# A transformer layer on eight cores: the second norm's transposes move to another PSUM bank, and GpSimd's gathers are placed anew among the gate products

## The chip, the cores and the metric

The kernel is one program that runs on all 8 cores of one Trainium2 chip. The 64 batch entries are split, 8 to a core; no core talks to another. The metric is the device time in microseconds (us) of the slowest core. Times inside a core are counted from the start of its span.

## The reference

For each entry, with 256 tokens of 256 channels, the layer computes a gated cross attention and then a gated mixture of experts:

```python
x = x + tanh(g_xattn) * attention(ctx, layernorm(x), ctx, mask, ...)   # 16 heads of 16, 120 keys, causal mask
x = x + tanh(g_ffn)   * experts(layernorm(x), w_router, w_fc, w_gate, w_proj)
# attention: softmax(q k^T / 4) v, with projections and biases for q, k, v and the output
# experts: softmax over 16 logits, the best two experts of each token, at most 32 tokens an expert,
#          silu(x w_gate) * (x w_fc), times w_proj; a token's result is the sum of its two experts'
#          rows, each weighed with its probability
```

## The kernel before

Every engine has its own queue, and the order in each queue is written out by hand; between engines there are semaphores, one for each kind of step, on which a queue waits for a step by its name and the number of the entry.

The first part is a loop of steps b = 0 to 7, one an entry (the names in quotes are functions on TensorE unless said otherwise). While entry b's attention is computed, the projections of entry b + 1 and the tail of entry b - 1 are laid between. On TensorE a step has this order: row maxima of the scores in four pairs ("maxima", L1203 and L1207), between them the turning of the next entry's normed input ("turn_inputs", L1136), the turning of the heads of the entry before (L1257, L1264), the key and value projection (L1153), the query projection (L1160), the output projection of the entry before ("attend", L1271). Then "shifts" (L1216), the scores (L1232, L1233), and the part that the change touches: "turn_normed" of entry b - 1 (four transposes of the second norm's rows, L1279), "turn_k" of entry b + 1 (L1173), "values(b, 0)" (L1248), "turn_q" of entry b + 1, first half (L1185), "values(b, 1)" (L1248), "turn_q", second half (L1185). The router's logits for four entries together follow "turn_k" in step 4 ("logits", L1288).

PSUM has eight banks: two named in, two max, two score, two out. "turn_normed" writes a bank that `norm_bank` gives: before the change the first out bank for every entry but entry 6, which uses the first in bank. ScalarE copies that bank into SBUF ("norm_turned", L545, step name x2T), after the eight exponentials of the step (L518) and before its half of "turn_k" (L525, L526), the copy of the values (L536) and the copies of the turned queries (L531). "values(b, 0)" writes the first out bank too, so TensorE waits there for the copy. The first in bank is used in a step by "turn_inputs", then by the key and value projection, which VectorE reads (the step named v), and then by "turn_q". VectorE takes the maxima (L738), the norms (L706), the low halves, and the routing.

The second part works on the experts in two groups of four entries. "dispatch" (L1337) gathers the tokens of each expert by products with one-hot matrices, "hidden" (L1354, eight units of two experts, steps gf0 to gf7) makes the gate and linear products, ScalarE takes tanh of the gates (L575), VectorE the products (L947, L949), "outputs" (L1384, steps pj0 and pj1 an entry) multiplies with w_proj. The results of entries 0 to 4 are written to DRAM by the SP queue and come back by token through GpSimd: "gather(n)" issues four indirect DMAs (L404) into rows that VectorE adds ("add_rows", L974). Entries 5 to 7 are brought back by products ("collect", L1395) with matrices that VectorE makes ("taken", L931) and GpSimd weighs ("weigh", L391), and VectorE closes them ("final", L982). Stores are issued by SP and ScalarE.

Of the kernel before, what the change touches and what calls it, by code (L numbers as in the profile page):

```python
# [33 lines left out]
B, T, C, S2, H = ROWS // CORES, 256, 256, 120, 16  # L34
# [7 lines left out]
GROUPS = B // GB  # L42
# [10 lines left out]
LAST = B - 1  # L53
GATHERED = 5
# [17 lines left out]
def build(nc, x, ctx_in, mask, g_x, g_f, Wk, bk, Wq, bq, Wv, bv, Wo, bo, w_r, w_fc, w_gate, w_proj,  # L72
          c_ident, c_upper, c_causal, c_iota, c_first, c_shift, out):
    st = ExitStack()
    with st:
# [118 lines left out]
              for f in ("in", "max", "score", "out")}  # L194
        score_banks = ps["score"] + ps["max"]
        rank_bank = (ps["in"][1], ps["score"][0])
        norm_bank = lambda b: ps["in"][0] if b == LAST - 1 else ps["out"][0]
        slot_banks = (ps["in"], ps["max"])
        hidden_banks = ps["score"] + ps["in"]
        collect_banks = ps["in"] + ps["score"][:1]  # L200
# [22 lines left out]
        dve_v = steps("dve_v", "v")  # L223
# [105 lines left out]
        def _(gp):  # L329
# [57 lines left out]
            def weigh(m):  # L387

                gp.wait_ge(dve_x.sem, dve_x.upto("take", m))
                for t in range(TT):  # L390
                    ins = nc.gpsimd.tensor_tensor(comb[m][:, t], comb[m][:, t], pk[:, t, GB - COLLECTED + m, :].unsqueeze(2)  # L391
                                                  .broadcast_to([P, E, CAP]), ALU.mult)
                ins.then_inc(gps_m.sem, 1)
# [62 lines left out]
            gp.wait_ge(pe_m.sem, pe_m.upto(f"ds{GB - 1}{CC - 1}", GROUPS - 1))  # L456
            gather(1)
            weigh(1)
            weigh(2)
            gp.wait_ge(pe_m.sem, pe_m.upto("gf4", GROUPS - 1))  # L460
            gather(2)
            gp.wait_ge(pe_m.sem, pe_m.upto("gf7", GROUPS - 1))
            gather(3)
            gather(GB)

        @block.scalar
# [648 lines left out]
        def _(pe):  # L1115
# [61 lines left out]
            def turn_q(b, t):  # L1177
                pe.wait_ge(dve_a.sem, dve_a.upto(f"qlo{t}", b))
                if b:
                    pe.wait_ge(dve_v.sem, dve_v.upto("v", b))  # L1180
                for f in range(2):
                    if t:
                        pe.wait_ge(act_a.sem, act_a.upto(f"qT0{'ab'[f]}", b))
                    for g in range(4):
                        ins = tr(ps["in"][f][:, g * P:(g + 1) * P].bitcast(F32R),  # L1185
                                 flat(qcat[:, t])[:, (4 * f + g) * P:(4 * f + g + 1) * P], ident_r[:, :])
                    ins.then_inc(pe_a.sem, 1)
# [48 lines left out]
            def values(b, f):  # L1236

                for g in (2 * f, 2 * f + 1):
                    bank = ps["out"][f]
                    if g == 0 and 1 <= b < LAST:  # L1240
                        pe.wait_ge(act_d.sem, act_d.upto("x2T", b - 1))
                    if g == 2 and b >= 1:
                        pe.wait_ge(dve_d.sem, dve_d.upto("x1", b - 1))
                    if g == 2 and b == GB:
                        pe.wait_ge(dve_gl.sem, dve_gl.upto("glog", 0))
                    pe.wait_ge(act_s.sem, act_s.upto(f"e{2 * g + 1}", b))
                    for j in range(4):
                        ins = mm(bank[32 * j:32 * (j + 1), (g % 2) * T:(g % 2 + 1) * T], vext[:, b % 2, 4 * g + j, :],  # L1248
                                 pT[0:S2, 4 * g + j, :], start=True, stop=True)
                    if g % 2:  # L1250
                        ins.then_inc(pe_d.sem, 1)
# [22 lines left out]

            def turn_normed(b):
                pe.wait_ge(dve_d.sem, dve_d.upto("xn2", b))
                for c in range(CC):
                    for t in range(TT):
                        ins = tr(norm_bank(b)[:, c * T + t * P:c * T + (t + 1) * P], xn2[:, b % GB, t, c * P:(c + 1) * P],  # L1279
                                 ident[:, :])  # L1280
                ins.then_inc(pe_d.sem, 1)
# [261 lines left out]
```

## Time and profile before

| | us |
|---|---|
| median of 3 runs (range) | 269.58 (268.84 to 271.26) |
| the profiled execution, its own time | 268.11 |
| its span, slowest core (core 5) | 266.3 |
| spans of the other cores | 261.3 to 266.0 |
| busy on core 5: TensorE / VectorE / ScalarE / GpSimd | 240.2 / 204.9 / 131.0 / 96.5 |

The table is read from the top: what is measured over several runs, what the profiled execution took by the same clock, and how much of that is the span between the first and the last instruction of the slowest core. A busy share is an average over parts that have different limits, so the argument below goes by stretches.

### The profile page before, as it was taken

How to read it: one execution, taken by the hardware profiler on the slowest of the kernel's cores; microseconds unless marked ns; L12 is line 12 of the kernel's file. 1: busy time of each engine (PE TensorE's matmuls, PEld its weight loads, DVE VectorE, ACT ScalarE, POOL GpSimd, SP SyncE). 2: the span in 40 equal slices, each digit the busy share in tenths (PEclk: the TensorE clock that was granted, in tenths of full speed). 3: DMA queues.
4: the chain of work that ended last, by engine and by line, in shares of the span. 5: the costliest groups of instructions: out<-in, count | busy, mean ns of one | idle time of the engine just before them, and what ended most of it. 6: DMA issues, size and time to landing. Idle time of an engine off the chain costs nothing. (4 is left out here: it accounts for less than half of the span.)

```text
span 266.3 us, 5277 instructions; the slowest of 8 cores (261.3 to 266.3 us)
## 1 busy us (share of the span) xinstructions
PE 240.2 (90%) x2035; PEld 197.5 (74%) x2035; DVE 204.9 (77%) x471; ACT 131.0 (49%) x263; POOL 96.5 (36%) x144
## 2 busy tenths in 40 slices
PE   5957799989999999999998999899999898996892
PEld 1745688968978978978976877778888476983772
DVE  2198888879898899897899896755578894844955
ACT  2363194485495495485394294275244453233410
POOL 5455352145146145144145030000134078664320
PEclk9998999999999999999999999999999999999998
DMA  6750374712623713003000000000000374223645
GB/s 144 192 143 0 65 193 104 191 55 62 171 68 62 188 52 60 5 0 56 12 0 1 2 0 2 0 2 0 0 2 0 116 184 137 42 81 117 142 99 197
DMA packets 24823, 19.64 MB, mean 74 GB/s; under 512 B 4192, under 2 KB 24032, under 8 KB 24800
## 3 DMA queue, kind: packets, MB, share of 16 engines
q1 hardware_dynamic: 18896, 13.42, 18.6%
q10 hardware_dynamic: 4944, 3.28, 5.9%
q0 software_dynamic: 960, 2.62, 4.3%
q8 instruction: 16, 0.26, 0.4%
q14 instruction: 7, 0.06, 0.1%
HBM read 14.60 MB, written 4.72 MB: 73 GB/s over the span
## 5 line engine op out<-in xcount | busy, mean ns | idle before, releaser
L738 DVE TENSOR_REDUCE shiftq<-ps_max 128x4 fp32r<-128x480 f32 x64 | 39.0, 651 | 7.9 <-PE ps_max L1207 7.8
L1207 PE MATMUL ps_max<-kbd,qT 128*128 128x256 f32 x128 | 34.6, 381 | 0.0
L378 POOL TENSOR_TENSOR veps<-mv,epst 128x2 f32<-128x2 f32 x8 | 1.6, 195 | 75.4 <-DVE mv L701 75.4
L1203 PE MATMUL ps_max<-maskneg,bigident 128*128 128x512 bf16 x64 | 25.3, 395 | 2.0 <-DVE shiftq L738 2.0
L1207 PEld LDWEIGHTS ps_max<-kbd,qT 128*128 128x128 f32 x128 | 25.4, 199 | 2.1 <-issue 0.3
L518 ACT ACTIVATE work<-ps_score 120x512 f32<-120x512 f32 x32 | 17.5, 610 | 6.6 <-PE ps_score L1233 6.6
L1384 PE MATMUL ps_out<-wp,hid 128*32 128x256 f32 x256 | 15.8, 383 | 4.4 <-DVE th L947 2.4
L1248 PE MATMUL ps_out<-work,vext 120*32 120x256 f32 x256 | 16.9, 384 | 2.5 <-ACT staged L545 1.9
L1185 PEld LDWEIGHTS ps_in<-ident_r,qcat 128*128 128x128 f32 x128 | 11.7, 139 | 8.7 <-issue 4.5
L531 ACT CAST qT<-ps_in 128x512 fp32r<-128x512 f32 x32 | 17.3, 598 | 1.2 <-PE ps_in L1185 1.2
L518 ACT ACTIVATE work<-ps_max 120x512 f32<-120x512 f32 x32 | 17.7, 625 | 0.0
L1232 PE MATMUL ps_score<-qT,kbd 128*120 128x256 f32 x64 | 16.2, 288 | 0.6 <-ACT shiftT L513 0.6
L1232 PE MATMUL ps_max<-qT,kbd 128*120 128x256 f32 x64 | 16.5, 292 | 0.0
L1185 PE MATMUL ps_in<-ident_r,qcat 128*128 128x128 f32 x128 | 14.0, 252 | 2.7 <-DVE qcat L788 2.3
L1233 PE MATMUL ps_max<-shiftT,shift 128*120 128x256 f32 x64 | 15.8, 280 | 0.0
L1233 PE MATMUL ps_score<-shiftT,shift 128*120 128x256 f32 x64 | 15.7, 279 | 0.0
L1384 PEld LDWEIGHTS ps_out<-wp,hid 128*32 128x32 f32 x256 | 7.3, 109 | 11.0 <-DVE th L947 2.9
L1271 PE MATMUL ps_out<-back_rows,turn_rows 128*128 128x256 f32 x64 | 15.1, 379 | 0.0
L513 ACT CAST shiftT<-ps_max 128x256 fp32r<-128x256 f32 x16 | 5.2, 376 | 20.0 <-PE ps_max L1216 20.0
L499 ACT CAST kcat<-in_rows 120x512 fp32r<-120x512 f32 x8 | 5.0, 620 | 20.3 <-DVE in_rows L754 14.8
L788 DVE SCALAR_TENSOR_TENSOR qcat<-rows_qy,qscale,qcat 128x256 fp32r<-128x256 f32 x32 | 13.9, 491 | 0.1
L706 DVE TENSOR_SCALAR turn_rows<-xin,mv,rstd 128x256 f32<-128x256 f32 x16 | 11.6, 766 | 2.5 <-POOL rstd L359 1.2
(217 smaller groups left out, 669.6 us busy)
## 6 DMA issues: line engine op xcount, KB each, us to landing
wg<-in_L_ffn_w_gate SPq DMA_DIRECT2D x4, 512.0 KB, 4.2
wf<-in_L_ffn_w_fc SPq DMA_DIRECT2D x4, 512.0 KB, 6.2
wp<-in_L_ffn_w_proj SPq DMA_DIRECT2D x4, 512.0 KB, 7.6
xin<-in_x ACTq DMA_DIRECT2D x6, 256.0 KB, 2.8
out<-x SPq DMA_DIRECT2D x5, 256.0 KB
outputs<-staged SPq DMA_DIRECT2D x2, 512.0 KB, 4.6
out<-x ACTq DMA_DIRECT2D x3, 256.0 KB
in_rows<-in_ctx ACTq DMA_DIRECT2D x6, 120.0 KB, 3.5
```

The costliest lines, as they stand in the source:

```text
L518: nc.scalar.activation(pT[0:S2, 2 * u:2 * u + 2, :], score_banks[u % 4][0:S2, :] .rearrange("p (h t) -> p h t", h=2), ACT.Exp).then_inc(ac ...
L531: nc.scalar.copy(qT[:, 4 * f:4 * f + 4, t * P:(t + 1) * P], ps["in"][f][:, :].rearrange("p (g t) -> p g t", g=4)).then_inc(act_a.sem, 1)
L738: V.tensor_reduce(shiftq[:, s, t, quad // 2, 4 * (quad % 2):4 * (quad % 2) + 4], ps["max"][u % 2][:, :].rearrange("p (h k) -> p h k", h=4) ...
L788: ins = V.scalar_tensor_tensor(qcat[:, t, :, r, :], heads(qf[:, t, :]), qscale[:, b % 2, t:t + 1], qcat[:, t, :, 0, :], ALU.mult, ALU.subt ...
L1185: ins = tr(ps["in"][f][:, g * P:(g + 1) * P].bitcast(F32R), flat(qcat[:, t])[:, (4 * f + g) * P:(4 * f + g + 1) * P], ident_r[:, :])
L1203: mm(bank[:, :].rearrange("p (h k) -> p h k", h=4), bigident[:, :], maskneg[:, s, t, :].unsqueeze(1).broadcast_to([P, 4, SP2]), start=True ...
L1207: ins = mm(bank[:, p * 2 * SP2:(p + 1) * 2 * SP2], qT[:, g, t * P:(t + 1) * P], kbd[:, HP * g:HP * (g + 1), :].rearrange("p h k -> p (h k) ...
L1232: mm(dst, kbd[:, h, 0:S2], qT[:, u, :], start=True, stop=False)
L1233: ins = mm(dst, shift[:, h % MH, :], shiftT[:, h // MH, :], start=False, stop=True)
L1248: ins = mm(bank[32 * j:32 * (j + 1), (g % 2) * T:(g % 2 + 1) * T], vext[:, b % 2, 4 * g + j, :], pT[0:S2, 4 * g + j, :], start=True, stop= ...
L1271: ins = mm(ps["out"][1][:, t * C:(t + 1) * C], yT[:, c, t * P:(t + 1) * P], wo[:, c, :], start=c == 0, stop=c == CC - 1)
L1384: ins = mm(ps["out"][f][j * CAP:(j + 1) * CAP, (q % 2) * C:(q % 2 + 1) * C], hid[:, e, b * CAP:(b + 1) * CAP], wp[:, e, :], start=True, st ...
```

## The change

Three edits on two engines. Entries 0 to 5 have their second norm turned into the first in bank, as entry 6 had already; entry 7 stays in the first out bank. With it the waits move: "values(b, 0)" waits no more for the copy x2T of entry b - 1; the first half of "turn_q(b + 1)" waits for it; and "turn_normed(b)" waits until VectorE has read the values of entry b + 2 from the in bank. On GpSimd, gather(2) waits for the gate product gf3 of the second group where it waited for gf4, and goes ahead of weigh(2), which it followed; gather(4) waits in addition for pj1 of entry 6.

```diff
-        norm_bank = lambda b: ps["in"][0] if b == LAST - 1 else ps["out"][0]
+        norm_bank = lambda b: ps["in"][0] if b < LAST else ps["out"][0]
...
             gather(1)
             weigh(1)
+            gp.wait_ge(pe_m.sem, pe_m.upto("gf3", GROUPS - 1))
+            gather(2)
             weigh(2)
-            gp.wait_ge(pe_m.sem, pe_m.upto("gf4", GROUPS - 1))
-            gather(2)
             gp.wait_ge(pe_m.sem, pe_m.upto("gf7", GROUPS - 1))
             gather(3)
+            gp.wait_ge(pe_o.sem, pe_o.upto("pj1", GATHERED + 1))
             gather(GB)
...
                     if t:
                         pe.wait_ge(act_a.sem, act_a.upto(f"qT0{'ab'[f]}", b))
+                    elif f == 0 and b >= 2:
+                        pe.wait_ge(act_d.sem, act_d.upto("x2T", b - 2))
...
                     bank = ps["out"][f]
-                    if g == 0 and 1 <= b < LAST:
-                        pe.wait_ge(act_d.sem, act_d.upto("x2T", b - 1))
...
             def turn_normed(b):
                 pe.wait_ge(dve_d.sem, dve_d.upto("xn2", b))
+                if b + 2 < B:
+                    pe.wait_ge(dve_v.sem, dve_v.upto("v", b + 2))
```

## Rows read from the trace of the kernel before

**Rows 1.** Spans and granted TensorE clocks: each die's median.

```profile
die 0 (median of its cores): 262.6 us, clock 0.983
die 1 (median of its cores): 265.2 us, clock 0.992
```

**Rows 2.** Timeline, core 5, TensorE, step 3: start us, us, instruction [idle before].

```profile
95.74 0.89 PE L1173 MATMUL ps_score<-ident_r,kcat 120*128 120x120 f32 x8
97.24 1.07 PE L1248 MATMUL ps_out<-work,vext 120*32 120x256 f32 x16 [0.61 <-ACT hid L545]
...
100.75 0.39 PE L1203 MATMUL ps_max<-maskneg,bigident 128*128 128x512 bf16 x1
...
101.69 0.60 PE L1136 MATMUL ps_in<-ident,turn_rows 128*128 128x128 f32 x4
```

**Rows 3.** Timeline, core 5, TensorE, step 0, which has no such wait.

```profile
36.56 0.92 PE L1173 MATMUL ps_score<-ident_r,kcat 120*128 120x120 f32 x8
...
40.92 0.39 PE L1203 MATMUL ps_max<-maskneg,bigident 128*128 128x512 bf16 x1
```

**Rows 4.** Timeline, core 5, ScalarE, step 3.

```profile
96.54 0.65 ACT L545 COPY hid<-ps_out 128x512 f32<-128x512 f32 x1
...
98.86 1.08 ACT L531 CAST qT<-ps_in 128x512 fp32r<-128x512 f32 x2
```

**Rows 5.** Timeline, core 5, VectorE, end of step 3.

```profile
99.28 1.80 DVE L706 TENSOR_SCALAR turn_rows<-xin,mv,rstd 128x256 f32<-128x256 f32 x2
101.42 1.22 DVE L738 TENSOR_REDUCE shiftq<-ps_max 128x4 fp32r<-128x480 f32 x2 [0.34 <-PE ps_max L1207]
```

**Rows 6.** Timeline, core 5, TensorE, step 1.

```profile
56.89 0.88 PE L1173 MATMUL ps_score<-ident_r,kcat 120*128 120x120 f32 x8
...
61.33 0.39 PE L1203 MATMUL ps_max<-maskneg,bigident 128*128 128x512 bf16 x1
```

**Rows 7.** Timeline, core 5, TensorE, step 4.

```profile
116.96 0.41 PE L1288 MATMUL ps_out<-staged,wr 128*32 128x256 f32 x2 [0.62 <-ACT hid L545]
```

**Rows 8.** Timeline, core 5, VectorE and TensorE, after step 5.

```profile
143.49 1.22 DVE L738 TENSOR_REDUCE shiftq<-ps_max 128x4 fp32r<-128x480 f32 x2
...
144.30 0.38 PE L1203 MATMUL ps_max<-maskneg,bigident 128*128 128x512 bf16 x1 [0.63 <-DVE shiftq L738]
```

**Rows 9.** Timeline, core 5, VectorE, after step 6.

```profile
162.76 1.22 DVE L738 TENSOR_REDUCE shiftq<-ps_max 128x4 fp32r<-128x480 f32 x2 [0.96 <-PE ps_max L1207]
```

**Rows 10.** Timeline, core 5: weigh(2), first of gather(2), gather(4); TensorE's turn_weights(2).

```profile
229.97 2.05 POOL L391 TENSOR_TENSOR biases<-biases,pk 128x512 f32<-128x512 f32 x2 [1.76 <-DVE biases L931]
232.42 1.15 POOL L404 DMA_INDIRECT xb<-outputs,idx  x1 [0.40 <-PE ps_score L1354]
...
250.08 0.94 POOL L404 DMA_INDIRECT in_rows<-outputs,idx  x1 [6.67 <-DMA outputs<-staged]
...
249.31 1.09 PE L1365 MATMUL ps_max<-ident,biases 128*128 128x128 f32 x8
```

**Rows 11.** The chain that ended last, core 5: add_rows(4).

```profile
261.07 0.80 DVE x L974 x2
```

**Rows 12.** Timeline, core 5, VectorE: beside weigh(0), beside none, beside weigh(2).

```profile
218.69 3.54 DVE L931 TENSOR_TENSOR xn<-iota,posc 128x512 f32<-128x512 f32 x2
...
228.61 1.28 DVE L931 TENSOR_TENSOR biases<-iota,posc 128x512 f32<-128x512 f32 x2
229.81 0.41 DVE L947 SCALAR_TENSOR_TENSOR th<-th,ps_in 128x256 f32<-128x256 f32 x1
```

**Rows 13.** Timeline, core 5: ScalarE's tanh of gf6 and gf7; TensorE's outputs(4).

```profile
238.42 0.66 ACT L575 ACTIVATE th<-ps_in 128x256 f32<-128x256 f32 x2 [2.94 <-PE ps_in L1354]
...
241.75 1.07 PE L1384 MATMUL ps_out<-wp,hid 128*32 128x256 f32 x16 [2.37 <-DVE th L947]
```

**Rows 14.** Timeline, core 0: the same two.

```profile
236.92 0.38 ACT L575 ACTIVATE th<-ps_in 128x256 f32<-128x256 f32 x1 [1.15 <-PE ps_in L1354]
...
240.25 1.07 PE L1384 MATMUL ps_out<-wp,hid 128*32 128x256 f32 x16 [0.58 <-DVE hid L949]
```

## The prediction

> **What bounds the kernel now.** I read the spans of the cores first. The slowest is core 5 with 266.3 us; its die has a median of 265.2, the other die 262.6, at granted clocks of 0.992 and 0.983, so it is not the clock, read over the span, that makes the slower die slow [rows 1]. Then I went through the timeline of core 5 step by step, engine by engine, at the places that the change touches. In the steps of the first part TensorE runs nearly without a gap; the reader should see the one gap that repeats. In step 3 the transposes of the keys begin at 95.74, right behind those of the second norm, and "values" begins at 97.24, after 0.61 us of idle time that ends with ScalarE's copy L545 [rows 2]. That copy starts at 96.54 and ends at 97.19 [rows 4]: TensorE had gone on to the keys 0.8 us before its start, but the copy stands behind the eight exponentials in ScalarE's queue. So the wait is one for ScalarE's order, not for its speed. The same gap, 0.61 to 0.62, stands in steps 2, 5 and 6, and in step 4 it stands in front of the logits [rows 7].
>
> **What the bank change takes off TensorE.** Step 0 has no second norm and no such wait, so it shows the rest of the sequence alone: from the key transposes at 36.56 to the first maxima of the next step at 40.92 are 4.36 us [rows 3]. In step 3 the same work goes from 95.74 to 100.75, 5.01 us [rows 2]. The wait is worth 5.01 - 4.36 = 0.65 us a step on TensorE. In step 1 the transposes came late by themselves (TensorE waited for VectorE's norm), and the sequence takes 61.33 - 56.89 = 4.44 [rows 6]; there only 0.08 is to be had.
>
> **What the moved waits cost.** "turn_q(b + 1, 0)" now waits for the copy. Without the old wait "values(3, 0)" would begin at about 95.74 + 0.85 = 96.6 and end near 97.6 (one call, 1.07 as recorded [rows 2]); the copy ends at 97.19 [rows 4]. The new wait is met with 0.4 us to spare, so it costs nothing; were that cover gone, TensorE would stand behind it with both turn_q, the second "values" and the next maxima, and at the worst lose what it had gained, no more, because the copy is the same one that it waited for before. The wait of "turn_normed(b)" for the values v of entry b + 2 is for a VectorE step that lies before the last two pairs of maxima, which TensorE has itself already waited for: nothing. The four transposes and the copy are the same work into another bank: nothing.
>
> **What is late next.** VectorE. The next step's "turn_inputs" (L1136) needs the normed input that L706 writes, done at 99.28 + 1.80 = 101.08, and TensorE is there at 101.69 [rows 2, 5]: 0.61 of slack, of which some 0.05 is the semaphore. L738 starts at 101.42 after 0.34 of idle time [rows 5]; it comes 0.3 earlier and then runs back to back, and the next VectorE step, the low half of the turned input, follows "turn_inputs". So of 0.65 in a step 0.57 can be kept. VectorE's chain begins at the output projection of the same step, so this bound moves along with TensorE and the gain repeats in each step. This is what I take for steps 2 and 3: 2 x 0.57 = 1.14.
>
> Step 4: the logits need the same copy, and the wait in front of them stays [rows 7]: 0.
>
> Step 5: the choice of the first expert stands on VectorE after the norm; L738 begins at 143.49 without any idle time before it, and TensorE waits 0.63 for it at 144.30 [rows 8]. Here VectorE is the bound over the whole stretch; a TensorE that is early waits 1.27 in place of 0.63: 0.
>
> Step 6: L738 at 162.76 had waited 0.96 for TensorE [rows 9], and ScalarE's copies of the turned queries, for which the router's rank product waits, follow TensorE too. All of it comes earlier: 0.65.
>
> Sum: 0.08 + 1.14 + 0 + 0 + 0.65 = 1.87 us. Between the bounds: nothing, if VectorE has less slack than I read, and 0.08 + 3 x 0.65 = 2.0, if it costs nothing at all.
>
> **What the GpSimd edits do.** weigh(2) ran from 229.97 to 232.02, gather(2) was issued from 232.42 on [rows 10]. Now gather(2) starts with gf3, one unit or some 2 us earlier, near 230.5; its four issues take about 4 x 1.2 = 4.8, and weigh(2) goes from about 235.3 to 237.4. The user of weigh(2) is "turn_weights(2)" at 249.31, twelve microseconds later [rows 10]; gather(2) comes earlier for its user. Both are covered; nothing gained either. The additional wait of gather(4) for pj1 of entry 6 is met when turn_weights(2) begins behind those products at 249.31, and gather(4) is held by its rows' store until 250.08 anyway [rows 10]: nothing; had that wait come later by 4 us it would begin to touch add_rows(4), at 261.07 [rows 11]. Behind gather(4) nothing is queued. The moved instructions count on VectorE too, since a weighing beside a VectorE operation can be dear: two L931 took 3.54 us beside weigh(0) and 1.28 elsewhere, while a L947 that reads PSUM took 0.41 beside weigh(2) [rows 12]. At its new place weigh(2) meets an idle VectorE on core 5 and on the other die at most the first L947 of unit 6. I take 0.
>
> The Trainium skill, page "SBUF — State Buffer", says that VectorE and GpSimd share a pair of ports with an exclusive lock, and that a VectorE operation with two SBUF inputs is fully blocked by a GpSimd one that reads SBUF. By that rule weigh(2) at its new place could block only VectorE's two-input SBUF operations, none of which stands between 235 and 238 us, so the sum by it is the same; the rows with 3.54 and 0.41 agree with it.
>
> **The sum.** The profiled execution took 268.11; 268.11 - 1.87 = 266.2. The median of the runs shown is 1.47 above it. I put the same difference on top: 269.58 - 1.87 = 267.7, or 0.7% less. About 1% is what a measurement of this kernel can tell from no change.
>
> **Rivals.**
>
> One: the end of the slow die gets shorter. On core 5 the tanh of gf6 starts at 238.42, after 2.94 idle, and together with that of gf7, which is one unit of products later; so VectorE's part of unit 7 is behind, and outputs(4) waits 2.37. On core 0 the same things are at 236.92 and 0.58 [rows 13, 14]. I found such late signals of TensorE on all cores of die 1, at gf6 on two of them and behind outputs(4) on the others, while gathers are in flight. If an earlier gather(2) clears gf6's place, the slow die may lose what sets it apart, 265.2 - 262.6 = 2.6 [rows 1]: 269.58 - 1.87 - 2.6 = 265.1. Against it: gather(3), which is not moved before it, is in flight at the other place. Chance 0.22.
>
> Two, the slower side: the same lateness grows. gather(2)'s transfers now lie beside gf4 to gf6 on every core. A late gate signal costs only when its unit is the sixth or seventh, since TensorE runs four units ahead of VectorE. If a second signal there comes late, the tail of the slow die loses as much again, 2.6: 269.58 - 1.87 + 2.6 = 270.3. It decides from the point at which both tanh of 6 and 7 are later than now against the end of TensorE's products by more than 1.9. Nothing in the rows speaks for more lateness rather than less. Chance 0.13.
>
> Three: VectorE is the bound throughout. If its chain from the output projection to L738 has no slack worth the name (say the norm L706, 1.80 now, gets longer when other work slides beside it), only step 6 pays: 269.58 - 0.7 = 268.9. For it is that VectorE has only 0.34 idle in front of L738 [rows 5]; against it, that the user of L706 is 0.6 late. A form of it is that the edit doesn't do what it says, because TensorE then waits at turn_q for the copy just as long: 269.6. Together 0.13.
>
> **How the numbers follow.** My forecast has 0.52, around 267.7, with 267.0 to 268.5 as its own range. Eight in ten: from 265.0 (rival one, just within) to 270.0, which takes in rival three and leaves out rival two and what lies beyond it. Faster by over 1% is below 266.9: rival one and a small part of the forecast, 0.28. Slower by over 1% is above 272.3: a tail of rival two, 0.05. The rest, 0.67, is within 1%.
>
> **What would show it.** In the profile after: the wait of L1248 for L545 is gone in steps 2, 3, 5, 6, and from L1173 to the next L1203 there are about 4.4 us; L1136 follows the end of L706 by under 0.1 in steps 2 and 3, and the step is 19.15 long in place of 19.7; step 4 is as long as it was; after step 5 TensorE waits for L738 by 1.2; the first dispatch comes 1.9 earlier. On GpSimd gather(2) starts with gf3, weigh(2) after it, gather(4) is still released by the DMA. The forecast fails if a wait for L545 shows up at L1185, if L738 delays the maxima in steps 2 and 3, or if the time from outputs(4) to the end differs from now by over a microsecond.

## The result and the profile after

The changed kernel takes 268.36 us (median of 12 runs, 266.01 to 269.24), the kernel before, run beside it, 269.72 (12 runs, 267.62 to 272.44). The ratio is 0.9943, with a 95% interval of 0.9916 to 0.9971: about 1.5 us less. The interval excludes no change, though the gain is under the 1% that the prediction set as its bound. Where a ratio here is not that of the two medians beside it, the medians hold executions in which one die was disturbed, and the ratio leaves them out. Forecast were 267.7 us, a range of 265.0 to 270.0, and 1.87 us of gain. Lines below the edits have moved: L706 is now L707, L738 is L739, L531 and L545 are L532 and L546, L1136 is L1137, L1173 is L1174, L1203 is L1206, L1248 is L1249, L1279 and L1288 are L1282 and L1291, L1354 is L1357 and L1384 is L1387.

First the cores, as they answer to [rows 1]:

```profile
core 1: 266.1 us, clock 0.978
...
die 0 (median of its cores): 264.5 us, clock 0.987
die 1 (median of its cores): 261.5 us, clock 0.981
```

The slower die is the other one now, and it is 3.0 us behind where it was 2.6. What sets the dies apart is a question of its own, and the experiments come to it. So the gain is not read from the spans, where start-up alone differs by some 2 us from core to core, but from intervals inside a core: the times between the starts of the second norm's transposes, which close a step. They agree on the eight cores within 0.06 us. From step 1 to step 7, and on to the hidden products of the first group:

| | 1 to 2 | 2 to 3 | 3 to 4 | 4 to 5 | 5 to 6 | 6 to 7 | 7 to hidden | sum |
|---|---|---|---|---|---|---|---|---|
| before, core 5 | 19.19 | 19.72 | 19.71 | 20.79 | 20.83 | 18.79 | 16.96 | 135.99 |
| after, core 1 | 19.09 | 19.25 | 19.29 | 20.78 | 20.80 | 18.26 | 16.96 | 134.43 |
| gained | 0.10 | 0.47 | 0.42 | 0.01 | 0.03 | 0.53 | 0.00 | 1.56 |
| forecast | 0.08 | 0.57 | 0.57 | 0 | 0 | 0.65 | 0 | 1.87 |

All of the gain is here, in the places where it was forecast, and each of the large terms is 0.10 to 0.15 short. From the last of these transposes, those of entry 7 in the hidden products, to outputs(4) nothing changed (45.8 to 45.9 us on all cores). The profiled execution itself took 267.92 us, where 266.2 was forecast for it: its core 1 reaches the transposes of step 1 at 57.72, 1.2 us later than core 5 did before, and from outputs(4) to outputs(7) it takes 16.26 us, where the cores of the slower die took 14.4 to 14.8 before. The last sign that the prediction named, a change of over a microsecond from outputs(4) to the end, did not show: 28.2 us on core 1, 28.0 on core 5 before.

The timeline of TensorE on core 1, step 3, answers to [rows 2]:

```profile
96.06 0.60 PE L1282 MATMUL ps_in<-ident,xn 128*128 128x128 f32 x4
96.42 0.87 PE L1174 MATMUL ps_score<-ident_r,kcat 120*128 120x120 f32 x8
97.22 1.07 PE L1249 MATMUL ps_out<-work,vext 120*32 120x256 f32 x16
98.22 0.87 PE L1188 MATMUL ps_in<-ident_r,qcat 128*128 128x128 f32 x8
99.03 1.07 PE L1249 MATMUL ps_out<-work,vext 120*32 120x256 f32 x16
100.08 0.93 PE L1188 MATMUL ps_in<-ident_r,qcat 128*128 128x128 f32 x8
100.85 0.39 PE L1206 MATMUL ps_max<-maskneg,bigident 128*128 128x512 bf16 x1
...
101.91 0.63 PE L1137 MATMUL ps_in<-ident,turn_rows 128*128 128x128 f32 x4
```

The reader should see that no row here carries a bracket with idle time any more: the first L1249 follows the keys at once. From L1174 to L1206 are 100.85 - 96.42 = 4.43 us (5.01 before). The two sides that TensorE meets, ScalarE and VectorE in the same step:

```profile
97.22 0.65 ACT L546 COPY hid<-ps_in 128x512 f32<-128x512 f32 x1
98.86 0.59 ACT L537 COPY yu<-ps_out 128x512 f32<-128x512 f32 x1
99.34 1.08 ACT L532 CAST qT<-ps_in 128x512 fp32r<-128x512 f32 x2
```

```profile
99.95 1.81 DVE L707 TENSOR_SCALAR turn_rows<-xin,mv,rstd 128x256 f32<-128x256 f32 x2
101.79 1.22 DVE L739 TENSOR_REDUCE shiftq<-ps_max 128x4 fp32r<-128x480 f32 x2
```

The copy L546 ends at 97.87 and its new reader, the first L1188, starts at 98.22: 0.35 to spare. L739 stands directly behind L707, where it had 0.34 idle [rows 5]. L707 ends at 101.76 and L1137 starts at 101.91, which is 0.59 behind the maxima ahead of it (L1206 at 101.32); before, it was 0.47 behind them (101.22 and 101.69). Both engines now wait for the norm, so VectorE has become the bound of the step.

The other places, in the order of [rows 7], [rows 8] and [rows 9] (TensorE in step 4 and after step 5; VectorE after step 6):

```profile
117.20 0.41 PE L1291 MATMUL ps_out<-staged,wr 128*32 128x256 f32 x2 [0.63 <-ACT hid L546]
...
144.53 0.38 PE L1206 MATMUL ps_max<-maskneg,bigident 128*128 128x512 bf16 x1 [1.08 <-DVE shiftq L739]
```

```profile
162.38 1.22 DVE L739 TENSOR_REDUCE shiftq<-ps_max 128x4 fp32r<-128x480 f32 x2 [0.39 <-PE ps_max L1210]
```

The logits' wait is what it was, 0.63. After step 5 TensorE arrives earlier and waits 1.08 instead of 0.63, for nothing. After step 6 the maxima waited 0.96 for TensorE and now wait 0.39, 0.57 less.

GpSimd on core 1, as it answers to [rows 10] (the bracket is the idle time and what ended it):

```profile
230.27 0.99 POOL L404 DMA_INDIRECT xb<-outputs,idx  x1 [2.42 <-PE ps_in L1357]
...
235.10 2.05 POOL L391 TENSOR_TENSOR biases<-biases,pk 128x512 f32<-128x512 f32 x2
...
238.29 0.99 POOL L404 DMA_INDIRECT turn_rows<-outputs,idx  x1 [1.14 <-PE ps_in L1357]
...
250.14 0.94 POOL L404 DMA_INDIRECT in_rows<-outputs,idx  x1 [7.20 <-PE ps_out L1387]
```

gather(2) and weigh(2) are where they were expected. gather(4) is released by the product pj1, not by the DMA that had released it before. Nobody waits for that: add_rows(4) on core 1 starts at 261.07 without a bracket.

### The profile page after: what moved, and what is told of

It is laid out like the page before. It is cut to its first block and busy times, and to the rows that moved or that the text cites. A ratio compares the mean times of both kernels' runs of the same rounds, so it can differ in the third digit from the quotient of the medians.

```text
span 266.1 us, 5277 instructions; the slowest of 8 cores (259.8 to 266.1 us)
## 1 busy us (share of the span) xinstructions
PE 241.6 (91%) x2035; PEld 198.2 (75%) x2035; DVE 204.7 (77%) x471; ACT 130.9 (49%) x263; POOL 96.3 (36%) x144
## 3 DMA queue, kind: packets, MB, share of 16 engines
q0 software_dynamic: 960, 2.62, 4.0%
## 5 line engine op out<-in xcount | busy, mean ns | idle before, releaser
L739 DVE TENSOR_REDUCE shiftq<-ps_max 128x4 fp32r<-128x480 f32 x64 | 39.0, 651 | 6.7 <-PE ps_max L1210 6.6
L1210 PE MATMUL ps_max<-kbd,qT 128*128 128x256 f32 x128 | 33.9, 374 | 0.0
L1206 PE MATMUL ps_max<-maskneg,bigident 128*128 128x512 bf16 x64 | 24.9, 389 | 2.5 <-DVE shiftq L739 2.5
L1387 PE MATMUL ps_out<-wp,hid 128*32 128x256 f32 x256 | 17.7, 402 | 3.9 <-DVE kcat L964 2.0
L1188 PEld LDWEIGHTS ps_in<-ident_r,qcat 128*128 128x128 f32 x128 | 12.3, 142 | 8.4 <-DVE qcat L789 4.1
L532 ACT CAST qT<-ps_in 128x512 fp32r<-128x512 f32 x32 | 17.5, 607 | 1.5 <-PE ps_in L1188 1.4
L1249 PE MATMUL ps_out<-work,vext 120*32 120x256 f32 x256 | 16.9, 384 | 0.0
L1188 PE MATMUL ps_in<-ident_r,qcat 128*128 128x128 f32 x128 | 14.6, 258 | 2.3 <-DVE qcat L789 1.8
L1387 PEld LDWEIGHTS ps_out<-wp,hid 128*32 128x32 f32 x256 | 7.9, 112 | 11.3 <-DVE hid L950 2.9
L707 DVE TENSOR_SCALAR turn_rows<-xin,mv,rstd 128x256 f32<-128x256 f32 x16 | 11.6, 767 | 2.5 <-POOL rstd L359 1.2
```

Of the source, the lines that this page charges most:

```text
L532: nc.scalar.copy(qT[:, 4 * f:4 * f + 4, t * P:(t + 1) * P], ps["in"][f][:, :].rearrange("p (g t) -> p g t", g=4)).then_inc(act_a.sem, 1)
L739: V.tensor_reduce(shiftq[:, s, t, quad // 2, 4 * (quad % 2):4 * (quad % 2) + 4], ps["max"][u % 2][:, :].rearrange("p (h k) -> p h k", h=4) ...
L1188: ins = tr(ps["in"][f][:, g * P:(g + 1) * P].bitcast(F32R), flat(qcat[:, t])[:, (4 * f + g) * P:(4 * f + g + 1) * P], ident_r[:, :])
L1206: mm(bank[:, :].rearrange("p (h k) -> p h k", h=4), bigident[:, :], maskneg[:, s, t, :].unsqueeze(1).broadcast_to([P, 4, SP2]), start=True ...
L1210: ins = mm(bank[:, p * 2 * SP2:(p + 1) * 2 * SP2], qT[:, g, t * P:(t + 1) * P], kbd[:, HP * g:HP * (g + 1), :].rearrange("p h k -> p (h k) ...
L1387: ins = mm(ps["out"][f][j * CAP:(j + 1) * CAP, (q % 2) * C:(q % 2 + 1) * C], hid[:, e, b * CAP:(b + 1) * CAP], wp[:, e, :], start=True, st ...
```

## The experiments

The twelve kernels ran on four chips; each ratio is to the kernel before on the same chip in the same session.

**One edit at a time.** The first three take the change apart: the bank and its waits without the GpSimd order, the GpSimd order alone, and the changed kernel with the old wait put back in front of "values(b, 0)".

```diff
# e1_bank_only: after, with GpSimd's order of before
# e2_gpsimd_only: before, with GpSimd's order of after
# e3_bank_and_old_wait: after, and in values(b, g):
                     bank = ps["out"][f]
+                    if g == 0 and 1 <= b < LAST:
+                        pe.wait_ge(act_d.sem, act_d.upto("x2T", b - 1))
```

> The bank change alone, GpSimd's queue as it was before. My theory (all of the gain is the wait taken off TensorE in steps 2, 3 and 6): the stretch from the norm transposes of entry 0 to those of entry 7 is 134.4 us long as in the changed kernel, against 136.0 before, and the time is the changed kernel's, a ratio to before of 0.994. Rival (the GpSimd edits carry some of it, or cost some of it): the stretch is 134.4 all the same, but the ratio lies away from 0.994, at 0.997 or higher if they gain, at 0.991 or lower if they cost.

> The GpSimd edits alone, the norm in the out bank as before. My theory: the stretch from the norm transposes of entry 0 to those of entry 7 stays 136.0 us, the ratio to before is 1.000 within its interval, and on the undisturbed die the time between the starts of outputs(4) and outputs(7) stays 11.96 us. Rival: the earlier gather(2) takes lateness out of the slow die, 0.990 to 0.997; or adds some, above 1.003.

> The changed kernel with the old wait of values(b, 0) for the copy x2T put back, so only the bank differs from before in the loop. My theory (the wait is the gain, the bank only allows its removal): TensorE idles 0.62 us before values again in steps 2, 3, 5 and 6, steps of 19.7 us, stretch 136.0, ratio 1.000. Rival (the in bank itself helps or hurts, through its other users): stretch shorter than 135.5 or longer than 136.5.

| | median us (range) | ratio [95%] | sum of the intervals |
|---|---|---|---|
| e1_bank_only | 268.73 (267.05 to 270.61) | 0.9952 [0.9913, 0.999] | 134.5 |
| e2_gpsimd_only | 270.06 (268.8 to 271.97) | 1.0007 [0.9979, 1.0035] | 136.0 |
| e3_bank_and_old_wait | 269.59 (267.81 to 271.66) | 1.0001 [0.9968, 1.0034] | 136.0 |

The bank edit carries everything (19.09, 19.28, 19.28, 20.78, 20.85, 18.27, 16.95); the GpSimd edits are worth nothing within 0.3%; and with the old wait in place the intervals are those of before again (19.2, 19.72, 19.72, 20.77, 20.85, 18.8, 16.95). So it is the removed wait that pays, and not the other bank. The row of the third kernel, TensorE on core 1 in step 3, carries the bracket of [rows 2] again:

```profile
96.54 1.07 PE L1251 MATMUL ps_out<-work,vext 120*32 120x256 f32 x16 [0.63 <-ACT hid L546]
```

**Why a step keeps only 0.45 us: the norm beside GpSimd.** The pair L707 takes 1.81, and over the first half of that time GpSimd subtracts the low half of an earlier entry, 99.73 to 101.02. In core 1's step 3:

```profile
99.73 1.29 POOL L385 TENSOR_TENSOR xl<-xn,xh 128x512 fp32r<-128x512 f32 x1
```

The experiment moves that subtraction behind the row masks and the low context in GpSimd's step.

```diff
                 if nxt2:
                     scale_in(b + 2)
-                if 2 <= b < GB + 2:
-                    low_half(b - 2)
                 if nxt2:
                     mask_rows(b + 2)
                     low_context(b + 2)
+                if 2 <= b < GB + 2:
+                    low_half(b - 2)
```

> The changed kernel with GpSimd's low half of entry b - 2 (L385, 1.28 us) moved behind the mask rows and the low context in each step. My theory: VectorE's norm L707 (two SBUF to SBUF operations, 1.81 us for the pair beside L385, 1.10 in step 1 without it) is what bounds steps 2, 3 and 5 now. Then L707 takes 1.1 in steps 2 to 4, TensorE's steps 2 and 3 fall from 19.25 and 19.29 to about 19.1, step 5 from 20.80 to about 20.1 (its wait of 1.08 for L739 falls to 0.4), the stretch from 134.4 to about 133.3, and the ratio to before is about 0.990. Rival (L707 is long for a reason of its own, or the mask rows take the place of L385 beside it): L707 stays at 1.8, stretch 134.4, ratio 0.994.

Measured: 266.63 us (266.26 to 268.8), ratio 0.989 [0.9852, 0.9927]; intervals 19.09, 19.15, 19.14, 20.78, 20.31, 18.26, 16.95, together 133.7, another 0.8 less. VectorE on core 1, step 3, and TensorE after step 5:

```profile
100.72 1.11 DVE L707 TENSOR_SCALAR turn_rows<-xin,mv,rstd 128x256 f32<-128x256 f32 x2
...
102.30 1.22 DVE L739 TENSOR_REDUCE shiftq<-ps_max 128x4 fp32r<-128x480 f32 x2 [0.47 <-PE ps_max L1210]
```

```profile
144.64 0.38 PE L1206 MATMUL ps_max<-maskneg,bigident 128*128 128x512 bf16 x1 [0.68 <-DVE shiftq L739]
```

The same instruction pair takes 1.11 instead of 1.81, L739 has idle time ahead of it again, and the step is 19.15 long, as the prediction had it. TensorE is the bound there once more. Step 5 fell by 0.5 and not by 0.7 as expected, and the sum to 133.7, not to 133.3. This version beats the kernel before; the bank alone had 0.9952 on the same chip, and there the intervals of the two ratios still touch, so the gain over it is read from the 0.8 us that the steps lose on all eight cores.

**VectorE's weights, and both together.** The second candidate takes VectorE's first batch of gate weights' low halves out of the last hidden products; the third kernel has both edits.

```diff
# e6_low_weights_late on after; e7_low_half_and_weights on e4_late_low_half
-                if u == 6:
-                    low_weights(0)
+            low_weights(0)
             low_weights(1)
```

> The changed kernel with the first of VectorE's two batches of gate weights' low halves taken out of the last hidden products, where it lies ahead of the hidden rows that TensorE waits for, and put behind them. On core 5 the second half of the gate products of the fifth entry then no longer waits 0.58 us for hid; on the core 1 wait of 1.55 us some 0.6 to 1.5 goes. Theory: these products are on the path to the end, so the tail of the undisturbed die gets shorter by 0.6 us and the time falls to 267.3 to 267.9. Rival: the low halves are now late instead, for the gate products that read them, and the wait moves there: tail unchanged within 0.2 us, time 268.2 to 268.6. The intervals between the second norm's transposes stay 19.09, 19.25, 19.29, 20.78, 20.80, 18.26 and 16.96 us under both.

> Both edits together: GpSimd's low halves behind the masks in every step, and VectorE's batch of gate weights' low halves behind the last hidden products. The parts lie in different stages, so their gains should add: stages 133.7 us as with the first edit alone (266.6 us), and 0.6 us less in the tail if the second is worth that: 266.0 us (265.6 to 266.4). If the second edit is worth nothing: 266.6 us.

(These texts, and one below, call the products of outputs(n) gate products; they are those with w_proj.)

Measured: 268.79 us (267.9 to 270.84), ratio 0.9971 [0.994, 1.0002] for the one and 266.82 (266.3 to 268.48), ratio 0.9878 [0.9835, 0.9922] for both. The theory of 0.6 us fails. The second half of the products of outputs(4) still waits, 0.38 to 0.39 instead of 0.58, for L950, the last products of the hidden rows themselves; from outputs(4) to outputs(7) are 11.77 us on core 4 instead of 11.96. That is 0.2 us, which the runs can't tell from nothing. The profiled execution of the one edit shows something else besides, on core 5, in the view by windows (length, then busy us of TensorE, its loads, VectorE, ScalarE and GpSimd, each with a count; then the granted clock, the share of DMA and GB/s):

```profile
195.00:200.00 5.00, 5.00 (x47) 5.00 (x47) 3.13 (x10) 2.01 (x5) 2.57 (x3) 1.00 0.00 0
200.00:205.00 5.00, 5.00 (x46) 4.74 (x48) 3.54 (x7) 1.80 (x5) 2.32 (x2) 0.87 0.00 0
205.00:210.00 5.00, 4.24 (x70) 1.96 (x63) 4.22 (x13) 1.62 (x4) 0.00 (x0) 0.83 0.23 78
...
230.00:235.00 5.00, 5.00 (x40) 5.00 (x39) 3.68 (x9) 1.36 (x4) 4.04 (x5) 0.81 0.27 77
```

The granted clock falls to 0.81 to 0.87 of full speed after a stretch in which TensorE was busy without a gap, and the 16 products of L1386 take 1.26 there, against 1.07. From the transposes of entry 7 to outputs(4) this core takes 47.7 us instead of 45.8. On core 5 of the changed kernel TensorE is busy without a gap from 195 to 205 and from 225 to 235 too, and the clock is 1.00. The edit isn't needed for it. All four kernels that ran on this chip, e5 to e8, show 0.81 to 0.85 from 230 to 235 us on the four cores of die 1, and 1.00 on the four of die 0, and e5 has neither of these two edits. On other chips the four cores of die 1 show 0.87 to 0.89 in these 5 us in the profile of e1, and 1.00 in those of e2 and e3; in that of e12 the four cores of die 0 show 0.81 to 0.88. The stretch takes 46.7 to 48.0 us on die 1 in e6 to e8; since two cores of die 0 at full clock took 47.0 as well, not all of that is shown to be the clock.

**GpSimd's other long operation.** In e7 the pair L707 of the second norm (tile xn; the recorded text says the first) takes 1.63 beside GpSimd's sum of x and the output bias. The next kernel moves that sum behind the masks.

```diff
# e8_bias_late, on e7_low_half_and_weights
-                if nxt:
-                    with_bias(b + 1)
                 if nxt2:
                     scale_in(b + 2)
-                if nxt2:
                     mask_rows(b + 2)
+                if nxt:
+                    with_bias(b + 1)
+                if nxt2:
                     low_context(b + 2)
```

> As the kernel with both edits, and GpSimd's sum of x and the output bias (two source tensors, one 128x512 result, 1.29 us) is moved behind the first norm's scale and the row masks of the step. VectorE's pair of 128x256 products of the first norm took 1.63 us beside it, against about 1.1 us where no such GpSimd operation runs. Theory of the shared port: the pair falls to 1.0 to 1.2 us, and the steps that VectorE bounds (after the fifth and sixth entries, 20.78 and 20.31 us) lose about 0.5 us each, 0.7 to 1.0 us in all: 265.2 us. Rival: the sum now falls beside another VectorE operation with two source tensors or one in the steps, which gets longer by as much: stages stay 133.7 us and the time stays that of the kernel with both edits; or the masks, which then come later or the next load of x, which waits for this sum, become late: 0.5 to 1.5 us longer.

Measured: 268.18 us (265.54 to 271.75), ratio 0.9893 [0.9854, 0.9932], the same as without the edit. The intervals are 19.09, 19.14, 19.14, 20.79, 20.29, 18.25: nothing. VectorE and GpSimd on core 5 in step 5, first the kernel without the edit, then the one with it:

```profile
132.30 1.63 DVE L707 TENSOR_SCALAR xn<-x,mv,rstd 128x256 f32<-128x256 f32 x2
...
139.84 0.29 DVE L842 SCALAR_TENSOR_TENSOR eq<-glog,first 128x128 f32<-128x128 f32 x1
```

```profile
133.23 0.73 DVE L707 TENSOR_SCALAR xn<-x,mv,rstd 128x256 f32<-128x256 f32 x2
...
139.85 1.25 DVE L842 SCALAR_TENSOR_TENSOR eq<-glog,first 128x128 f32<-128x128 f32 x1
...
139.63 1.32 POOL L372 TENSOR_TENSOR xb<-xin,biases 128x512 f32<-128x512 f32 x1
```

The pair falls from 1.63 to 0.73, more than expected, and an operation of 0.29 in another place grows to 1.25, because the sum now starts just ahead of it. 0.90 is gained and 0.96 lost: the rival, nearly to the last digit. The Trainium skill, page "SBUF — State Buffer", section "SBUF: two separate sides", says that the port pair which the two engines share is locked for a whole instruction, and that a VectorE operation takes part in this if it runs in a two-port mode or has two SBUF inputs. The trace agrees: L842 has two inputs in SBUF, starts 0.22 behind L372 and ends 0.15 behind it (141.10 and 140.95), while L739, which reads PSUM, takes 1.22 in each of these kernels.

**What makes one die slow.** Take the stretch from the start of outputs(4) to that of outputs(7). In the profiles of before and after it is 11.96 to 11.99 us on the four cores of one die, and on the other 14.4 to 14.8 before the change, 13.3 to 16.3 after. The experiments above show the same two groups, 11.8 to 12.0 and 13.3 to 17.8 (the 18.7 in the texts below took the last row of outputs(7) for its first; 16.3 is right). The rows of a quick core (core 4 of the changed kernel) and a slow one (core 1), TensorE and then ScalarE's copies of the products:

```profile
238.55 1.07 PE L1387 MATMUL ps_out<-wp,hid 128*32 128x256 f32 x16 [0.57 <-DVE hid L950]
240.57 1.93 PE L1387 MATMUL ps_out<-wp,hid 128*32 128x256 f32 x32
243.17 1.93 PE L1387 MATMUL ps_out<-wp,hid 128*32 128x256 f32 x32 [0.66 <-ACT xnT L601]
...
239.68 0.59 ACT L601 COPY staged<-ps_out 128x512 f32<-128x512 f32 x1 [1.00 <-PE ps_out L1387]
```

```profile
240.57 1.07 PE L1387 MATMUL ps_out<-wp,hid 128*32 128x256 f32 x16 [1.55 <-DVE hid L950]
242.60 2.29 PE L1387 MATMUL ps_out<-wp,hid 128*32 128x256 f32 x32
246.88 2.98 PE L1387 MATMUL ps_out<-wp,hid 128*32 128x256 f32 x32 [1.99 <-DVE kcat L964]
...
242.75 0.58 ACT L601 COPY staged<-ps_out 128x512 f32<-128x512 f32 x1 [2.47 <-PE ps_out L1387]
```

The products of the half entry take 1.07 on both. The copy starts 239.68 - 238.55 = 1.13 behind their start on core 4, and 242.75 - 240.57 = 2.18 on core 1: the signal is about 1 us late. TensorE itself is not, since its next products start 2.02 and 2.03 behind this start; and this copy waits for these products alone, as the wait for its buffer lies ahead of the copy of the first half. Gathers are in flight then. Five kernels ask whether they are the cause, and by what.

```diff
# e5_no_gathers: no indirect DMAs, no wait for their rows
-                        nc.gpsimd.indirect_dma_start(rows[:, k, t, :], ... ap=idx[:, g, t, k, b:b + 1] ...)
# e9_rows_without_index
+                        nc.gpsimd.dma_start(rows[:, k, t, :], in_dram[n][(k * TT + t) * P:(k * TT + t + 1) * P, :])
# e11_rows_by_sync_queue: the same as sp.dma_start, in SyncE's program
# e12_rows_in_order: indirect DMAs kept; order = 128 - partition
+                V.tensor_scalar(isum[:, :, :, :], isum[:, :, :, :], 0.0, order[:, 0:1], ALU.mult, ALU.add)
                 V.tensor_copy(idx[:, g], isum[:, :, :, :])
# e10_fourth_gather_late
-            gather(3)
             gp.wait_ge(pe_o.sem, pe_o.upto("pj1", GATHERED + 1))
+            gather(3)
             gather(GB)
```

> The changed kernel without any of the gathers of rows (its eight groups of indirect DMAs are left out, so the experts' rows are never fetched and the final sum adds whatever lies in the buffers). On one die of every profile so far the stretch from the start of the gate products of the fifth entry (outputs(4)) to those of the eighth (outputs(7)) takes 11.96 us on each of its cores, on the other die 13.3 to 18.7 us, with TensorE's signals reaching ScalarE 1 to 1.8 us late. Theory: the gathers' traffic, which runs in this stretch, delays these signals on one die. Then all eight cores show 11.9 to 12.0 us, the two dies' spans come within 0.7 us of each other (261.5 to 262.2), and the time falls by some 2.5 us, to about 266. Rival: the signals are late for a reason that has nothing to do with the gathers (matmul rows beside ScalarE's and VectorE's traffic, the die itself). Then one die still shows over 13.3 us and the time stays at 268.0 to 268.6. The stretch from the first to the hidden products' step is 134.4 us under both.

> The changed kernel with its 20 indirect DMAs replaced by 20 plain DMAs of the same size on the same GpSimd queue (128 rows of 1 KB each, taken in order and not by index, so the summed rows are not the right ones). Without any gather all eight cores took 11.96 us from the start of outputs(4) to that of outputs(7), and with them the first die takes 13.3 to 18.7 us. Theory A: it is the traffic of 128 KB each from memory that makes TensorE's signals late: then plain DMAs do the same, 13.3 us and more on one die, time 268.0 to 268.6. Theory B: it is the indirect form (row addresses worked out on GpSimd or by the queue): then all cores show 11.96 us and the time is 265 to 266.

> The changed kernel with the fourth gather moved behind the same product as the fifth, so that both are issued back to back from about 246.9 us on (fifth entry's gate products start at 238). Theory A (the gathers' packets delay TensorE's signals while they are in flight): the first half of the stretch, outputs(4) and outputs(5), loses its lateness on the slower die (2.6 us from start to start of each entry, as on the other die), and what follows 247 us gets later instead; the fifth gather ends 5 us later, about 256 us, and the final sums of its entry wait for it, 0 to 2 us: time 267.5 to 270. Rival: the lateness in outputs(4) and (5) stays, and so is not tied to the gather in flight at that moment.

> As the run with plain DMAs in place of the gathers, but issued by SyncE on its hardware queue, behind the same waits; GpSimd does nothing in their place. It tells the traffic from the software queue of GpSimd. If the bytes alone make the signals of one die late: 13.3 us or more there from outputs(4) to outputs(7), time 268.0 to 268.6. If GpSimd's queue or its making of descriptors does: all eight cores 11.96 us, time 265 to 266. The stages before are 134.4 us under both.

> The changed kernel with its 20 indirect DMAs kept, but every list of indices replaced by the same ordered one, rows 128 down to 1 of the experts' outputs, so that each gather reads 128 neighbouring rows (the summed rows are not the right ones). Plain DMAs of as many rows in order left all eight cores at 11.96 us from outputs(4) to outputs(7), with GpSimd's queue and with SyncE's. Theory A: the indirect form itself makes TensorE's signals late on one die: then 13.3 us and more on four cores, as in the changed kernel, time 268.0 to 268.6. Theory B: the scattered row addresses do: then all eight cores 11.96 us and 265 to 266 us.

(The kernel has five gathers of four DMAs, 20 in all; "eight groups" in the first of these texts is wrong.)

| | median us (range) | ratio [95%] | outputs(4) to outputs(7), eight cores |
|---|---|---|---|
| e5_no_gathers | 264.87 (264.45 to 268.29) | 0.9779 [0.9718, 0.9841] | 11.96 to 11.99 |
| e9_rows_without_index | 263.59 (262.92 to 265.79) | 0.9815 [0.974, 0.9889] | 12.03 to 12.07 |
| e11_rows_by_sync_queue | 264.44 (262.87 to 264.89) | 0.981 [0.9744, 0.9877] | 11.96 to 12.00 |
| e12_rows_in_order | 269.26 (267.63 to 271.31) | 1.0003 [0.9962, 1.0044] | 11.88 to 11.97 on one die, 13.7 to 16.1 on the other |
| e10_fourth_gather_late | 272.28 (270.94 to 276.89) | 1.0112 [1.0073, 1.015] | 11.95 to 12.02 on seven, 12.90 on core 1 |

Core 1 of the kernel with plain DMAs on GpSimd's queue, and core 7 of the one with indirect DMAs in order:

```profile
239.26 1.07 PE L1387 MATMUL ps_out<-wp,hid 128*32 128x256 f32 x16 [0.66 <-DVE hid L950]
241.28 1.93 PE L1387 MATMUL ps_out<-wp,hid 128*32 128x256 f32 x32
243.88 1.93 PE L1387 MATMUL ps_out<-wp,hid 128*32 128x256 f32 x32 [0.66 <-ACT xnT L601]
```

```profile
241.10 1.07 PE L1391 MATMUL ps_out<-wp,hid 128*32 128x256 f32 x16 [1.54 <-DVE hid L953]
243.13 2.28 PE L1391 MATMUL ps_out<-wp,hid 128*32 128x256 f32 x32
247.40 1.93 PE L1391 MATMUL ps_out<-wp,hid 128*32 128x256 f32 x32 [1.99 <-DVE kcat L967]
```

Without gathers the two dies are alike. The same bytes in plain DMAs of as many 1 KB rows, on either queue, leave them alike. Indirect DMAs with an ordered list bring the lateness back. So neither the bytes nor GpSimd's queue nor the scatter of the addresses makes the signals late, but the indirect form. To the form belongs that GpSimd takes longer over it: its four issues of gather(3) last from 238.83 to 243.48 in the kernel with the ordered list, and those of the plain DMAs from 237.91 to 240.12; the runs don't part the one from the other. Why the form does it, and why on one die alone, stays open. Which die it is goes with the chip or the session: die 0 was behind in nearly every execution with indirect DMAs on the chips of e1 to e11, and in all twelve of the changed kernel in the first session, die 1 in nearly every one on the chip of e12, and in the first profile of before.

Set beside the changed kernel's ratio of 0.9943, the three kernels without indirect DMAs are 1.3 to 1.6% faster (0.9943 less 0.9815 and 0.9779), or some 3.5 to 4.4 us. That is an estimate from four or five executions each, on other chips, with intervals of 0.6 to 0.8% either way. Not all of it is lateness. From the transposes of entry 7 to outputs(4) these kernels take 45.0 us instead of 45.8, on both dies of e9 and e11 (one core 45.5) and on die 0 of e5, because VectorE's L932 is no longer held up beside weigh(0), and TensorE no longer waits 0.80 for VectorE behind it. Core 4 of the changed kernel, then of e9:

```profile
217.27 3.55 DVE L932 TENSOR_TENSOR xn<-iota,posc 128x512 f32<-128x512 f32 x2
```

```profile
217.58 1.28 DVE L932 TENSOR_TENSOR xn<-iota,posc 128x512 f32<-128x512 f32 x2
```

One core of e4 and one of e7, which have the gathers, show the same 1.3 for L932 and the same 45.0. So 0.8 us are the price of that hold-up, and 2.7 to 3.6 us are left for the lateness and what follows from it, about twice what the change gained. The times of the recorded texts, 266 for e5 and 265 to 266 for e9 and e11, were too high (264.87, 263.59 and 264.44); they leave out these 0.8 us.

The late fourth gather shows that the lateness moves with the gather. With gather(3) moved away, three cores of the slower die take the 12 us of the quick one, and core 1 is late once, by 0.9, in the first of the entries. Behind outputs(7), where both gathers now lie, the first copy of the products comes 2.7 to 6.7 us behind their start on the cores of die 0 (2.0 to 2.5 in the changed kernel), and 1.14 on those of die 1. Core 0, TensorE and ScalarE:

```profile
248.71 1.93 PE L1387 MATMUL ps_out<-wp,hid 128*32 128x256 f32 x32
252.97 0.59 ACT L601 CAST xl<-ps_out 128x512 fp32r<-128x512 f32 x1 [6.32 <-remote]
```

The tie to a core's own gather isn't exact. On core 1 of the changed kernel the second copy of outputs(6), at 249.90, comes 3.02 behind the start of the products, where 1.99 is usual, while this core issued gathers up to 242.94 and from 250.14 on. Whether a neighbour's gather does this isn't shown.

The kernel as a whole loses (272.28 us, above the 267.5 to 270 of the recorded text), since gather(4) now stands behind gather(3); on core 5 the last sum waits for it, where it had waited for nothing:

```profile
259.32 1.80 DVE L975 SCALAR_TENSOR_TENSOR x<-in_rows,wk,x 128x256 f32<-128x256 f32 x4 [2.63 <-DMA in_rows<-outputs,idx]
```

## Why the prediction came out as it did

- *The wait is one for ScalarE's order, and goes.* Shown by its absence in steps 2, 3, 5 and 6, and by e3, where it comes back and takes the whole gain with it.
- *4.4 us from the keys to the next maxima.* 4.43, not the 4.36 of step 0 on which the sum was built. Step 0 was the wrong model by 0.07: in the later steps the second "turn_q" stands behind ScalarE's copies L532 and takes 0.93 instead of 0.87. This is the first part of what is missing in the 0.65 of step 6, which measured 0.53.
- *Of 0.61 us of slack, 0.05 is the semaphore.* This step failed. L1137 comes 0.15 behind the recorded end of L707 and not under 0.1, so steps 2 and 3 kept 0.47 and 0.42 instead of 0.57, and were 19.25 and 19.29 long instead of 19.15. A handover of 0.05 does stand in the rows, but between other engines: ScalarE's copy ends at 97.19 and TensorE starts at 97.24 [rows 2, 4]. The one asked for stood in the trace of before as well, on core 5, where TensorE waits for this same norm of entry 1 and starts 0.14 behind its end at 23.11. VectorE, then TensorE:

```profile
21.12 1.99 DVE L706 TENSOR_SCALAR turn_rows<-xin,mv,rstd 128x256 f32<-128x256 f32 x2 [1.14 <-issue]
23.25 0.63 PE L1136 MATMUL ps_in<-ident,turn_rows 128*128 128x128 f32 x4 [0.93 <-DVE turn_rows L706]
```

The working around this step held: VectorE is late next, the bound moves along, the gain repeats.
- *Step 4 unchanged, step 5 bound by VectorE.* Both held (0.01 and 0.03). TensorE's idle wait is 1.08, forecast was 1.2 to 1.27.
- *First dispatch 1.9 earlier.* 1.56, the sum of the above.
- *GpSimd edits worth nothing.* Shown by e2, 1.0007. gather(2) at 230.27 and weigh(2) at 235.10 stand where they were put (230.5 and 235.3). *gather(4) still released by the DMA* was wrong: it is released by pj1, at 250.14 on core 1 and already at 246.72 on core 5. The slack behind it covers that.
- *Rival one, the slow die's end gets shorter.* Not so: 3.0 us between the dies, 2.6 before. Its ground was right, since late signals do come with gathers in flight; the objection that gather(3) remains at the other place was the stronger, and e10 shows it by moving that gather. In the one profile of each kernel the lateness leaves the first place: between the two halves of outputs(4) two of the slow cores took 3.2 and 3.4 us before, and none takes more than 2.62 after (1.65 on the quick ones). The stretch to outputs(7) is no shorter for it on the slowest core, 16.26 for 14.84. The kernels without indirect DMAs show that the room is there.
- *Rival two, more lateness.* e2 has the same GpSimd order and no loss.
- *Rival three, VectorE bound throughout.* In part: it is the bound of steps 2 and 3 now, yet only after 0.4 to 0.5 us of the wait were kept. What the rival named in brackets, that L706 gets longer when other work slides beside it, was the case already: e4 takes GpSimd's work away and 1.81 becomes 1.11.

The number came out 0.7 us high of its forecast (268.36 for 267.7). The gain was 0.3 short, mostly by the two mis-sized terms; the rest is within what such medians scatter. For the one profiled execution the miss was 1.7 us, most of it outside the change: a start 1.2 later, and 1.4 more of the lateness that no term of the sum covered.

## What to carry over

When a wait is taken away, ask how long the next engine's own work is and what lies beside it: here 0.1 us more between VectorE's end and TensorE's start took 0.10 and 0.15 off two terms of 0.57, and moving one GpSimd subtraction off the norm was worth another 0.8 us. Size a handover by a row of the same two instructions. Moving a GpSimd operation gains nothing where it only meets another VectorE operation that it blocks (0.90 gained and 0.96 lost): look at which ones it will meet, and lay it beside those that read PSUM. An execution's slow die may be the kernel's own doing; a run without the suspected traffic says so in one comparison, and a look at the other stretches says how much of its gain is something else.

## What the runs showed of the hardware

- The pair of 128x256 VectorE operations L707 takes 0.73 us alone (e8, core 5), 1.11 when a GpSimd operation of 0.59 has started 0.2 ahead of it (e4, core 1, step 3), and 1.63 to 1.81 when one of 1.29 has (e7, core 5; changed kernel, core 1).
- In the kernels with indirect DMAs TensorE's signals reach ScalarE about 1 us late (2.18 against 1.13) on the cores of one die, and on time on those of the other; plain DMAs of the same size leave both dies on time.
- VectorE's norm L707 and TensorE's L1137 behind it are 0.14 to 0.15 us apart in the records; ScalarE's copy L545 and TensorE's L1248 behind it 0.05.
- The granted clock of the window from 230 to 235 us was 0.81 to 0.89 on all four cores of one die in six profiles (e1, e5 to e8, e12), and 1.00 on the other die; in such a stretch of e6, 16 products took 1.26 us against 1.07.
